# A four-layer graph network on one core: five instead of four of sixteen edge tiles gathered by DMA, and another queue for one store

### What is the reference?

```python
def _L1_gnn_ref(x, edge_index, edge_attr, node_types, ...):
    h = ...                                            # [128, 768], one W_type per node type
    row, col = (edge_index[0], edge_index[1])          # 2048 edges
    m_in = jnp.concatenate([h[row], h[col]], axis=1)
    m = jax.nn.relu(m_in @ msg_W1 + msg_b1) @ msg_W2 + msg_b2
    ew = ...                                           # one weight per edge
    m = m * ew
    agg = jax.ops.segment_sum(m, col, num_segments=n)
    agg = jax.nn.relu(agg @ agg_W1 + agg_b1) @ agg_W2 + agg_b2
    h = h + agg
    h = h @ out_W + out_b
    h = h + x
    return layernorm(h)

x = _layernorm(x + _L0_gnn_ref(...)); x = _layernorm(x + _L1_gnn_ref(...))
x = _layernorm(x + _L2_gnn_ref(...)); x = _layernorm(x + _L3_gnn_ref(...))
```

### What does the change do?

Tile 11 is gathered by DMA as well. The new BY_DMA has five entries; the first four keep their buffers in turn and tile 15 moves to two slices of G, where the index rows for the one-hots lie, so its gathers wait until the one-hots are made and also until the four others' rows have landed. The store of Q to DRAM moves from the GpSimd queue to SP. SP's two waits (before the loads of qk and agg_W1, and before the loads into G) now include tile 15. The order of the tiles and the PSUM pairs of the gathers follow. Some semaphores of the last layer are merged under one name each (lowest, exped, weights), with counts shifted to match; this part of the diff is left out here.

```diff
         def gather_pair(t):
-            return (TP, HP, SB)[t % 3] if t < BY_PE - 2 else (SB, HP)[t - BY_PE + 2]
+            return (TP, HP, SB)[t % 3] if t < BY_PE - 1 else HP
...
-        BY_DMA = [12, 13, 14, 15]
+        BY_DMA = [11, 12, 13, 14, 15]
         BY_PE = ET - len(BY_DMA)
-        EDGES = [0, 1, 2, 3, 4, 5, 6, 7, 8, 12, 9, 13, 10, 14, 15, 11]
+        EDGES = [0, 1, 2, 3, 4, 5, 11, 6, 7, 12, 8, 13, 9, 14, 10, 15]
...
-        first_rows = [Hs[:, 0, :], Hs[:, 1, :], elT[:, 1, :], elT[:, 2, :]]
-        second_rows = [lay[:, 0, :], lay[:, 1, :], xT[:, :], tmp[:, 2, :]]
+        first_rows = [Hs[:, 0, :], Hs[:, 1, :], elT[:, 1, :], elT[:, 2, :], G[:, 0, :]]
+        second_rows = [lay[:, 0, :], lay[:, 1, :], xT[:, :], tmp[:, 2, :], G[:, 1, :]]
...
                 if n == L1D["agg_W1", 0]:
-                    sp.wait_ge(ev("rows1"), 64)
+                    sp.wait_ge(ev("q_sum"), 2)
+                    sp.dma_start(ends_dram[1], tmp[:, 2, :]).then_inc(ev("ends1"), 16)
+
+                    sp.wait_ge(ev("rows1"), 96)
...
                 if n == L2W1[0, 0]:
-                    sp.wait_ge(ev("oh_made"), BY_PE)
+                    sp.wait_ge(ev("rows_relu"), len(BY_DMA))
...
             def rows_sum(t):
                 i = BY_DMA.index(t)
-                dve.wait_ge(ev(f"rows{i // 2}"), 64)
+                dve.wait_ge(ev(f"rows{min(i // 2, 1)}"), 64 if i < 4 else 96)
...
-            for i in range(len(BY_DMA)):
+            for i in range(4):
                 rows(i, 0)
-            pool.wait_ge(ev("q_sum"), 2)
-            pool.dma_start(ends_dram[1], tmp[:, 2, :]).then_inc(ev("ends"), 16)
-            pool.wait_ge(ev("ends"), 32)
-            for i in range(len(BY_DMA)):
-                if i == len(BY_DMA) - 1:
+            pool.wait_ge(ev("ends1"), 16)
+            for i in range(4):
+                if i == 3:
                     pool.wait_ge(ev("pq_hi"), 3)
                     pool.wait_ge(ev("pq_lo"), 3)
                 rows(i, 1)
+
+            pool.wait_ge(ev("oh_made"), BY_PE)
+            pool.wait_ge(ev("rows1"), 64)
+            for j in range(2):
+                rows(4, j)
```

More of the change, by code:

```diff
@@ L1066, in turn3 @@
             def turn3(v):
-                pe.wait_ge(ev("weights3"), v + 1)
+                pe.wait_ge(ev("weights"), NG + v + 1)
                 if v >= 2:
@@ L1140, in turn2 @@
             def turn2():
-                pe.wait_ge(ev("weights2"), 1)
+                pe.wait_ge(ev("weights"), NG + H3 + 1)
                 for r in range(REL):
@@ L1549, in exp3 @@
             def exp3(v):
-                act.wait_ge(ev("lowest3"), v + 1)
-                act.activation(weight3(v), score3(v), ACT.Exp, bias=low3[:, v:v + 1], scale=-1.0).then_inc(ev("exped3"), 1)
+                act.wait_ge(ev("lowest"), NG + v + 1)
+                act.activation(weight3(v), score3(v), ACT.Exp, bias=low3[:, v:v + 1], scale=-1.0).then_inc(ev("exped"), 1)
             def turned3_out(v):
@@ L1617, in _ @@
                 act.activation(half(G[:, 1, :], h), SB[:, h, 0:HALF], ACT.Copy).then_inc(ev("xr_out"), 1)
-            act.wait_ge(ev("lowest2"), 1)
-            act.activation(weight3(H3), score3(H3), ACT.Exp, bias=run3[:, 3:4], scale=-1.0).then_inc(ev("exped2"), 1)
+            act.wait_ge(ev("lowest"), NG + H3 + 1)
+            act.activation(weight3(H3), score3(H3), ACT.Exp, bias=run3[:, 3:4], scale=-1.0).then_inc(ev("exped"), 1)
             act.wait_ge(ev("xr_half"), 1)
@@ L1803, in lowest3 @@
                 done(dve.tensor_tensor_reduce(s, s, far3[:, :, :].rearrange("p r n -> p (r n)"), 1.0, 3e38, ALU.add, ALU.min,
-                                              low3[:, v:v + 1]), "lowest3")
+                                              low3[:, v:v + 1]), "lowest")
             def weights3(v):
-                dve.wait_ge(ev("exped3"), v + 1)
+                dve.wait_ge(ev("exped"), NG + v + 1)
                 w, total = weight3(v), inv3[:, v:v + 1]
                 done(dve.tensor_tensor_reduce(w, w, cnt3[:, :, :].rearrange("p r n -> p (r n)"), 1.0, 0.0, ALU.mult, ALU.add,
-                                              total), "weights3")
+                                              total), "weights")
             def inverses(v0, v1):
@@ L2184, in _ @@
             scores2(1, AC[:, 1, :], 3)
-            done(dve.tensor_reduce(lowest, run3[:, 0:REL], mybir.AxisListType.X, ALU.min), "lowest2")
-            dve.wait_ge(ev("exped2"), 1)
+            done(dve.tensor_reduce(lowest, run3[:, 0:REL], mybir.AxisListType.X, ALU.min), "lowest")
+            dve.wait_ge(ev("exped"), NG + H3 + 1)
             done(dve.tensor_tensor_reduce(weight3(H3), weight3(H3), cnt3[:, :, :].rearrange("p r n -> p (r n)"), 1.0, 0.0,
-                                          ALU.mult, ALU.add, total), "weights2")
+                                          ALU.mult, ALU.add, total), "weights")
             step(dve.tensor_scalar(total, total, TINY, None, ALU.add))
@@ L2220, in rows @@
                 pool.indirect_dma_start(second_rows[i] if j else first_rows[i], None, ends_dram[j],
-                                        bass.IndirectOffsetOnAxis(ap=idx[:, 1 - j, t:t + 1], axis=0)).then_inc(ev(f"rows{i // 2}"), 16)
+                                        bass.IndirectOffsetOnAxis(ap=idx[:, 1 - j, t:t + 1], axis=0)).then_inc(ev(f"rows{min(i // 2, 1)}"), 16)
             pool.wait_ge(ev("p_out"), 1)
```

### Where does the old version spend its time?

The page is one execution under the profiler, slowest core; times in us unless marked ns, Lnnn a source line. Parts: engine busy times, 40 slices in busy tenths (PEclk is TensorE's granted clock), DMA queues, the critical chain, the costliest instruction groups (busy, mean ns, idle before and its releaser), DMA issues.

```text
span 423.8 us, 6012 instructions
## 1 busy us (share of the span) xinstructions
PE 404.3 (95%) x2194; PEld 333.5 (79%) x2194; DVE 304.5 (72%) x609; ACT 200.9 (47%) x308; POOL 19.1 (5%) x29
## 2 busy tenths in 40 slices
PE   6998998999999999999999899999999999999994
PEld 3575868889888865987799699995456989999962
DVE  5863877898899678976575946952688867767763
ACT  2154366677576423554468644101124647645511
POOL 4000000000000000000144000010000000000000
PEclk9999999999999999999999999999999999999998
DMA  8999999999999606999255999089999957700001
GB/s 296 363 400 402 399 401 402 387 401 397 402 402 366 230 12 238 375 403 402 83 186 152 372 400 346 15 310 392 345 347 338 365 206 257 264 2 2 0 2 37
DMA packets 43509, 117.61 MB, mean 277 GB/s; under 512 B 4580, under 2 KB 5201, under 8 KB 43224
## 3 DMA queue, kind: packets, MB, share of 16 engines
q1 hardware_dynamic: 42248, 113.27, 71.1%
q0 software_dynamic: 800, 3.93, 2.9%
q10 hardware_dynamic: 432, 0.02, 0.1%
HBM read 116.04 MB, written 1.18 MB: 277 GB/s over the span
## 4 chain that ended last, share of the span: by engine, by line
PE 56%; issue 20%; DMA 10%; DVE 7%; ACT 3%; SPq 3%; POOL 1%; POOLq 0%; DVEq 0%; ACTq 0%
PE AC L553 7%; PE HP L553 6%; PE AC L537 6%; PE HP L537 6%; PE AC L842 5%; DMA G<-L_gnn_a_dst_dram 4%; DMA raw<-L_gnn_W_dram 4%; DMA Hs<-L_gnn_agg_b_dram 2%; PE HP L962 2%; PE SB L980 2%; PE TP L962 2%; PE AC L932 2%; PE TP L648 2%; PE AC L831 2%; PE AC L833 1%
## 5 line engine op out<-in xcount | busy, mean ns | idle before, releaser
L1644 DVE TENSOR_TENSOR parts<-raw,parts 128x1152 fp32r<-128x1152 f32 (+1 forms) x70 | 89.6, 1310 | 20.6 <-ACT parts L1209 19.9
L1209 ACT ACTIVATE parts<-raw 128x1152 fp32r<-128x1152 f32 (+1 forms) x70 | 76.6, 1123 | 21.7 <-DMA raw<-L_gnn_W_dram 12.0
L553 PE MATMUL HP<-parts 128*128 128x384 f32 x306 | 58.4, 344 | 1.0 <-DVE parts L1644 0.7
L553 PEld LDWEIGHTS HP<-parts 128*128 128x128 f32 x306 | 52.7, 188 | 3.7 <-DVE parts L1644 1.5
L553 PE MATMUL AC<-parts 128*128 128x384 f32 x228 | 43.1, 341 | 0.9 <-DVE parts L1712 0.6
L537 PE MATMUL AC<-raw,elT 128*128 128x384 f32 x128 | 43.3, 486 | 0.0
L553 PEld LDWEIGHTS AC<-parts 128*128 128x128 f32 x228 | 39.2, 188 | 2.3 <-DVE parts L1712 0.8
L537 PEld LDWEIGHTS AC<-raw,elT 128*128 128x128 f32 x128 | 23.4, 190 | 14.2 <-issue 0.5
L537 PE MATMUL HP<-raw,xT 128*128 128x512 f32 (+1 forms) x84 | 33.7, 548 | 0.3 <-ACT xT L1198 0.3
L1672 DVE CUSTOM_DVE_ANT_0 tmp<-Hs,G 128x768 f32<-128x768 f32 (+1 forms) x24 | 20.8, 868 | 15.6 <-ACT Hs L1247 7.7
L537 PEld LDWEIGHTS HP<-raw,xT 128*128 128x128 f32 x84 | 15.3, 190 | 13.5 <-issue 9.1
(11 more groups left out here) (288 smaller groups left out, 681.1 us busy)
## 6 DMA issues: line engine op xcount, KB each, us to landing
raw<-L_gnn_W_dram SPq DMA_DIRECT2D x42, 1152.0 KB, 15.0
raw<-L_gnn_W_type_dram SPq DMA_DIRECT2D x12, 1152.0 KB, 10.5
raw<-L_gnn_W_dram SPq DMA_DIRECT2D x16, 768.0 KB, 8.3
raw<-L_gnn_msg_W_dram SPq DMA_DIRECT2D x6, 1152.0 KB, 16.0
raw<-L_gnn_agg_W_dram SPq DMA_DIRECT2D x4, 1152.0 KB, 10.5
G<-L_gnn_a_src_dram SPq DMA_DIRECT2D x10, 384.0 KB, 12.5
G<-L_gnn_a_dst_dram SPq DMA_DIRECT2D x10, 384.0 KB, 13.1
raw<-L_gnn_W_dram SPq DMA_DIRECT2D x6, 384.0 KB, 6.0
```

The lines of the kernel that those rows point to most:

```text
L553: return pe.matmul(o, x[:, kt * P:(kt + 1) * P], w[:, j, :], start=start and first, stop=stop and final)
L1209: act.activation(hi_of(k), half_of(k), ACT.Copy).then_inc(ev("hi_made"), 1)
L1644: dve.tensor_tensor(lo_of(k), half_of(k), hi_of(k).bitcast(F32), ALU.subtract).then_inc(ev("lo_made"), 1)
```

### How fast was the old version?

| | |
|---|---|
| median of 3 runs | 424.75 us (424.6 to 428.46) |
| the profiled execution's own time | 425.75 us |
| its span | 423.8 us |
| PE busy | 404.3 us (95%) |
| DVE busy | 304.5 us (72%) |
| ACT busy | 200.9 us (47%) |
| PE of one tile: 8 gather matmuls, 4 scatter matmuls | 1.40 us and 0.71 us of weight loads |
| first scatter of the edge loop begins | 219.26 us |
| the 72 matmuls of the product with agg_W2 (TP) | 267.11 to 275.44 us |
| the 36 matmuls with out_W (AC) | from 275.19 us |

### What happened to the run time?

The kernel now needs 0.88% more time.

The changed kernel took 430.15 us (median of 4 runs, 428.26 to 431.8) against 424.68 us for the kernel before, a ratio of 1.0088 with a 95% interval of 1.0053 to 1.0123. It is slower, and lies outside the range that was forecast.

What follows compares the result with a forecast made beforehand. The prediction took the edge loop (TensorE, then VectorE) and the weight queue as two chains meeting at the joining; 1.8 us gained became a wait, summing to -0.9 to +0.8, likeliest -0.2: 424.5 us, range 422.8 to 426.3.

Steps and rivals of the forecast that it cites:

- two chains: Edge loop, then TensorE products to 275.44 us; beside it the weight queue and wqk products, reaching the joining at 273.64.
- a gain of the edge loop would turn into a wait: At out_W, which needs both joined halves: TensorE's 1.8 us become a wait, its matmuls ending about where they did.
- SP's later wait before the loads into G: On the weight queue: costs nothing, since the six weight chunks ahead still fill the queue.
- the size of the queue's shift: SP's release before the weight loads: near 231.7 us, 0.8 later than before; wqk products end near 274.4.
- The store's 3.6 us: Q ready at 213.86 us, stored by SP; its gathers can start near 217.5 instead of 221.44.
- the 3.2 us: Landing of the last of four gathers, 3.2 us after its issue, giving 227.0; only then two more issues.
- within 2 us: At the joining: the weight queue's chain (273.64 us) and TensorE's products (275.44) meet this closely.
- The gain of the edge loop: Last scatter at about 246.0 us instead of 247.87, 1.8 gained, as tile 11 leaves TensorE (1.40 us).
- The premise: In the edge loop, the added 0.62 us of addition and ReLU fall where VectorE had idle time.
- strongest way to a slower end: Fifth tile's gathers land 3 us later than the four did; queue, wqk and next layer's loads shift, for 426.8 us.

### Why was the prediction wrong?

The main cause of the measured loss (430.15 us against 424.68, ratio 1.0088) is the late start of the weight queue. SP may load agg_W1 and what follows only when all gathered rows have landed, and with a fifth DMA tile that is 4.5 us later. All such differences between traces are taken here on the common start, which sets the store of P at 208.06 us in each. In the kernel before, the same delay alone, by one more wait of SP, gave a ratio of 1.0106 (1.0070 to 1.0142); in the changed kernel, with SP no longer waiting for the fifth tile, it fell from 1.0088 to 1.0019 (0.9984 to 1.0054). The traces agree in size: in the changed one the out_W matmuls begin at 279.66 us on the common start instead of 275.19, 4.5 us later, and its span is 4.35 us longer (430.0 against 423.8) once the 1.85 us are taken off that were lost before the change acts.

**The structure was read rightly.** The prediction said that two chains run beside each other and meet at the joining of h and agg, that the one through the weight queue and the twelve wqk products decides there, and that a gain of the edge loop would turn into a wait. The changed trace agrees: the joining starts at 280.35 us, at the end of the last wqk product (279.35 + 0.96), and the first of these had been released by the load of k2. With the queue held, ScalarE's order turned and eight of the twelve products left out the loss was gone (1.0000, 0.9975 to 1.0025), while with the order turned and all twelve it was 1.0125. That SP's later wait before the loads into G costs nothing was right too: with SP released by the fourth landing it still held that load until 244.74 us, and the first wqk product began at 261.76 us on the common start (262.85 in that trace), against 261.63 before.

**The step that failed most is the size of the queue's shift.** The prediction put SP's release 0.8 us later than before; it came 4.5 us later. The terms, from the moment when Q is ready (215.72 us in the changed trace):

| term | forecast, us | measured, us |
|---|---|---|
| store of Q until the first gather of second ends | 3.6 | 5.0 |
| four issues by GpSimd | 6.3 | 6.05 |
| from the end of the fourth issue until GpSimd goes on | 3.2 | 4.2 |
| two issues for the fifth tile | 2.2 | 3.4 |
| landing of the last, from the end of its issue | 3.2 | 2.9 |
| sum | 18.5 | 21.55 |

The terms were also added wrongly: 227.0 + 2.2 + 3.2 is 232.4 us, not the 231.7 that was written, so that the forecast's own terms gave 1.5 us later and not 0.8. The other 3.0 us are the store (1.4), the wait after the fourth issue (1.0) and the fifth tile's issues (1.2), less 0.55 on the two terms that were set too long. The store's 3.6 us had no row of the same store behind it: in the kernel before, from its issue

```profile
215.93 0.60 POOL L2232 DMA_DIRECT2D second_ends<-tmp  x1
```

to the first gather at 221.44 took 5.5 us. Of the 4.2 us only a part is landing: with SP released by the fourth landing, SP went on at 229.69 us and GpSimd, behind the same count, at 230.42, 0.73 us later. The prediction took the 3.2 us, which SP had waited, for GpSimd too.

By itself the store's move brought the release 2.1 us forward (228.78 against 230.90 on the common start). The fifth tile then took it back three times over: its two gathers may start only when the others have landed, at 230.98 us, and SP goes on at 237.27, 6.3 us later. The Trainium skill's page "DMA: Bandwidth & Descriptors", section "Anatomy of one DMA", gives a DMA about 2.0 us of fixed cost beside its bytes over 436 GB/s; for the 393 KB of one gather that is an estimate of 2.9 us. The last gather took 2.9 us from the end of its issue to SP's release, but 4.5 us from the start of its issue, so the trace agrees only if the issue is not counted.

**The slack was read too large.** The prediction let the two chains meet "within 2 us", from the joining at 273.64 to the end of TensorE's product at 275.44. But what out_W waits for is ScalarE's high part of the joined half, which was ready at 274.76 us, and out_W started at 275.19. So the queue's chain could slip by some 0.4 us and not 1.8: of the joining's 4.9 us, 4.5 arrived at out_W.

**A route was missing.** The weight queue also holds TensorE back earlier. ScalarE makes the high parts of out_W before it copies msg_W2's product, so a late out_W delays that copy. With the queue held alone TensorE idled 3.45 us there and ran the next 72 matmuls in 9.90 us instead of 8.44. In the profiled execution of the changed kernel this route cost nothing, as TensorE came later itself; in the changed kernel with 18 small extra matmuls, which kept the clock up, it idled 2.59 us there. The Trainium skill's page "Perfetto Trace Analysis", section "Tensor Engine Instruction (MATMUL, LD_WEIGHTS)", says that ScalarE's queue is a strict first-in, first-out one; the trace with the queue held agrees, as the product was complete before 258.5 us and its copy started at 261.31, behind the three high parts. Turning the order removed that idle time, but returned no time in all (1.0125), since TensorE then idled 4.37 us at the joining. The two routes stand behind each other, and the second hid the removal of the first; the second alone was not removed.

**The gain of the edge loop did not come.** The prediction put the last scatter 1.8 us earlier than 247.87. On the common start it came at 249.03. Of these 1.16 us of delay 0.92 are the clock: the twelve small matmuls in front of it took 2.52 us instead of 1.60, and the scatter before them had begun 0.24 us late. So the loop itself came out about even, and the 1.8 us were missing. The premise was that the fifth tile's work falls into idle time of VectorE. But its first addition comes early in VectorE's program, and VectorE waited 2.06 us for the rows to land, ahead of low parts that TensorE needed; TensorE waited with it, 1.18 us. And where the two kinds of tiles alternate a pair took 3.38 us, in both traces, while VectorE's work on it is 3.4 us (two low parts 1.83, addition 0.95, ReLU 0.62), so there is no idle time there. A tile formed on TensorE took 2.08 us a step where no DMA tile stood beside it. So a DMA tile adds 1.30 us to the pair, and in the other's place saves about 0.8 us, an estimate from these rows, and not 1.8.

**The clock was not forecast, and it did not decide.** TensorE ran at 1.2 GHz from about 249 to 255 us of the changed trace, and msg_W2's product started 3.4 us later on the common start (255.95 against 250.72 us as the traces show them), nearly all of it lost in that stretch. With the small extra matmuls that kept the clock up there the changed kernel took 430.64 us, no better: TensorE then waited 2.59 us for ScalarE's copy, behind the late out_W.

**The other side was named, but priced too low.** The prediction's strongest way to a slower end, the fifth tile's gathers landing 3 us later with all the queue behind them, is what happened in kind, with 4.5 us in place of 3. It was given 426.8 us, and the kernel took 430.15. The price let TensorE's slack take up some 1 us of the delay, and the slack was 0.4. It also left out that a TensorE that has waited can go on at half clock: in the two traces with a late queue and a full clock until then, that was 1.5 us on 72 matmuls.

### What carries over to other kernels?

When a change makes a transfer later, follow everything that stands behind its semaphore, first of all the loads that another engine holds back for it, and price the release as a sum of issue, landing and the next issue, each from the slowest row in the same queue and not the best. Measure the slack at the instruction that really waits, not at the end of a neighbouring one. Moving work off the engine that looks full can gain nothing when its replacement stands early in another engine's program and waits there for a DMA. Where two routes end at nearly the same time, removing one can show nothing; cut both before a theory is dropped.

### What was not expected of the hardware?

- After TensorE idled 3.45 us, in the kernel with the queue held, the next 72 matmuls took 9.90 us instead of 8.44; after 2.59 us, in the changed kernel with small extra matmuls that fill TensorE's gaps, 9.90 again. In these two executions the wait was followed by time at the lower clock (0.50 from 264 to 266 us in the first) and so cost about 1.5 us beyond itself. In another execution of the second of these kernels the mean granted clock was 0.999, and it took 430.49 us all the same.
- GpSimd's issue of one gather of 128 rows of 3 KB took from 0.94 to 2.22 us in the kernel before, and from 0.95 to 1.78 us in the changed one, with the same instruction and shapes.
- SP and GpSimd, waiting for the same count of the same semaphore, went on 0.73 us apart, SP first (229.69 and 230.42 us, in the changed kernel with SP released by the fourth landing).
- Executions of one kernel differ by the stretches at half clock that they happen to have: with the queue released the changed kernel took 424.76 us at a mean granted clock of 0.996 and 429.87 at 0.988, more than the effects that were sought.
